# Running the first expert layer on lists of tokens in place of all tokens

**Trace summary.** One profiled execution on the slowest core, in us unless ns is written; L12 is line 12 of the kernel. 1 busy time (PEld: TensorE's weight loads), 2 busy tenths in 40 slices (PEclk: granted clock), 3 DMA queues, 4 the chain that ended last, 5 costly groups with the idle time before them and its releaser, 6 DMA issues. The chain is left out here.

```text
span 4418.6 us, 98145 instructions
## 1 busy us (share of the span) xinstructions
PE 3746.2 (85%) x38180; PEld 2049.0 (46%) x38180; DVE 3217.2 (73%) x4905; ACT 2715.3 (61%) x5216; POOL 615.0 (14%) x1602
## 2 busy tenths in 40 slices
PE   3659999999999979999957698999999975889337
PEld 2434444444444448888845233333333323555236
DVE  6569999999999955555565798899999968554414
ACT  3538888878888853333336487788888872443135
POOL 3001111111111100000000000000000000443254
PEclk9879999999999979999979799999999987995568
DMA  4863333333323210000029524423323214110113
GB/s 156 266 171 59 59 57 53 63 55 54 64 51 65 53 59 1 0 0 0 0 67 273 123 56 87 93 48 61 57 51 60 48 41 130 41 41 28 73 26 95
DMA packets 309636, 307.82 MB, mean 70 GB/s; under 512 B 34854, under 2 KB 248810, under 8 KB 308328
## 3 DMA queue, kind: packets, MB, share of 16 engines
q1 hardware_dynamic: 305128, 298.43, 29.4%
q0 software_dynamic: 4096, 3.74, 0.3%
HBM read 181.09 MB, written 124.56 MB: 69 GB/s over the span
## 5 line engine op out<-in xcount | busy, mean ns | idle before, releaser
L863 ACT ACTIVATE arenaA<-psum 128x512 f32<-128x512 f32 (+2 forms) x3840 | 2031.1, 580 | 628.1 <-PE psum L766 393.8
L887 DVE TENSOR_REDUCE mp<-psum 128x2 f32<-128x802 f32 x2048 | 1967.0, 991 | 201.3 <-PE psum L718 152.9
L718 PE MATMUL psum<-kst,arenaA 48*128 48x401 bf16 x4096 | 1012.8, 345 | 135.8 <-DVE mp L887 74.9
L766 PE MATMUL psum<-arenaA,kst 51*128 51x256 bf16 (+1 forms) x6656 | 1069.5, 274 | 17.0 <-DMA arenaA<-mrow 15.5
L807 PE MATMUL psum<-arenaA,arenaB 128*32 128x256 f32 x13312 | 1069.1, 393 | 2.4 <-ACT osb L871 2.3
L766 PEld LDWEIGHTS psum<-arenaA,kst 51*128 51x128 bf16 (+1 forms) x6656 | 404.9, 97 | 652.6 <-ACT arenaA L863 550.3
L718 PEld LDWEIGHTS psum<-kst,arenaA 48*128 48x128 bf16 x4096 | 310.2, 94 | 338.4 <-DVE mp L887 229.0
L807 PEld LDWEIGHTS psum<-arenaA,arenaB 128*32 128x32 f32 x13312 | 262.8, 108 | 339.2 <-issue 172.3
L1327 ACT ACTIVATE arenaB<-psum,stat 128x512 f32<-128x512 f32 x256 | 175.9, 687 | 358.7 <-PE psum L1282 358.7
L1398 DVE SCALAR_TENSOR_TENSOR arenaB<-psum,stat,arenaB 128x512 f32<-128x512 f32 x256 | 191.5, 748 | 281.2 <-ACT arenaB L1327 272.4
L891 DVE TENSOR_REDUCE mps<-psum 128x6 f32<-128x768 f32 x256 | 245.3, 959 | 129.7 <-PE psum L729 127.6
(11 more groups left out here) (219 smaller groups left out, 4289.1 us busy)
## 6 DMA issues: line engine op xcount, KB each, us to landing
kx_d<-arenaB SPq DMA_DIRECT2D x96, 400.2 KB
kst<-kx_d SPq DMA_DIRECT2D x256, 150.1 KB
kst<-kx_d SPq DMA_DIRECT2D x256, 100.1 KB
vx_d<-arenaB SPq DMA_DIRECT2D x32, 768.0 KB
arenaB<-vx_d SPq DMA_DIRECT2D x32, 768.0 KB
arenaB<-in_ctxT SPq DMA_DIRECT2D x32, 400.2 KB, 5.3
kst<-kx_d SPq DMA_DIRECT2D x256, 50.0 KB
qs_d<-arenaB SPq DMA_DIRECT2D x48, 256.0 KB, 3.4
```

The source lines that it names most:

```text
L718: return pe.matmul(psum[:, bank, 0:SC], qst[rows, g, hp, qt * P:(qt + 1) * P], kst[rows, g, hp, k0:k0 + SC], start=True, stop=True)
L766: last = pe.matmul(ps[:, hp, :], kst[rows, g, hp, t * P:t * P + m], qst[rows, g, hp, :], start=True, stop=True)
L863: act.activation(p_ring[0:m, grp % 4, 2 * e:2 * e + 2, 0:n], psum[0:m, t_bank(c, q, u, e), 0:2 * n].rearrange("p (j q) -> p j q", j=2), AC ...
L887: dve.tensor_reduce(mp[:, par, qt, hp:hp + 3:2, quarter], psum[:, bk:bk + 2, 0:SC], AX.X, ALU.max, negate=True).then_inc(s.s_free, 1)
```

**Old kernel.**

| what | value |
|---|---|
| median of 3 runs | 4411.38 us (4376.97 to 4412.38) |
| the profiled execution, its time / its span | 4420.33 us / 4418.6 us |
| busy in the span: TensorE, VectorE, ScalarE, GpSimd | 85%, 73%, 61%, 14% |
| mean granted TensorE clock, share of full speed | 0.913 |
| stage b's Gelu (L1327), 256 instructions, mean of one | 687 ns |
| stage b's bias and product (L1398), 256 instructions, mean of one | 748 ns |
| stage e's scatter to the lists, 64 indirect DMAs, busy | 62.4 us |

**Reference program.**

```python
probs = softmax(einsum('bsd,ed->bse', x, router_w))      # E = 8
token_probs, probs_idx = top_k(probs, 2)
gates = sum(token_probs[..., None] * one_hot(probs_idx, E), -2)
def body(acc, params):                                   # for each of the 8 experts
    w1w, w1b, w2w, w2b, wgw, wgb, g = params
    y = gelu(einsum('bsd,fd->bsf', x, wgw) + wgb)        # D = 128, F = 512
    h = y * (einsum('bsd,fd->bsf', x, w1w) + w1b)
    out = einsum('bsf,df->bsd', h, w2w) + w2b
    return (acc + out * g[..., None], None)
# the layer's input is layernorm(x); its result is added to x
```

**Patch.** Stage b is rebuilt on lists. `xb_d` holds a region of 4,096 rows for each of the eight experts; during stage a it is filled with a row that marks a slot as empty, in ten DMAs. After the gates GpSimd scatters each token to two regions with 64 indirect DMAs, as in stage e. VectorE computes a table of 23 tiles of 512 rows (at most 8,192 / 512 + 7 are needed), with the expert and the first row of each. Each engine then reads the expert of a tile into a register and uses it as an index into the weights, and the sync engine reads the row for the load. Each tile is transposed on TensorE, its weights are split into high and low parts anew, its outputs are scaled on ScalarE and scattered to `ye_d` by four indirect DMAs, and at the end `ye_d` is loaded and added to `x`. The chunks of all tokens, the gates' transposes and the product of gates and output biases are gone. The constant rows of `kst` are set again in stage c, as the tile now holds the output biases in between.

```diff
+        xb_d = scratch("xb_d", [E * TOK + 512, RW], F32)
...
-            if c.name == "a":
-                for tile in (kst, kss):
+            if c.cross:
+                for tile in (kst, kss)[0:c.ns]:
...
+                if c.name == "a" and q % 5 == 4 and q < 5 * FILLS:
+                    n = slice(26 * (q // 5), 26 * (q // 5) + 26)
+                    sp.dma_start(xb_d.rearrange("(p n) w -> p n w", p=P)[:, n],
+                                 fill[:, :].unsqueeze(1).to_broadcast([P, 26, RW])).then_inc(filled_b, 16)
...
-        def ffn_pe(pe, c):
...
+                link(tt(t_n, src[:, TILES - 1, :], tot[:, TILES - 1, :], ALU.add))
...
+            if not c.capacity:
+                pack_table(dve, link)
...
+            pool.wait_ge(c.filled, c.fills)
             for t in range(TILES):
                 for j in range(2):
-                    pool.indirect_dma_start(xe_d, bass.IndirectOffsetOnAxis(slot_of[:, j, t:t + 1], 0), xr[:, t, :], None,
-                                            bounds_check=E * CAP - 1, oob_is_err=False).then_inc(s.sent, 16)
+                    pool.indirect_dma_start(c.lists, bass.IndirectOffsetOnAxis(slot_of[:, j, t:t + 1], 0), xr[:, t, :], None,
+                                            bounds_check=E * c.region - 1, oob_is_err=False).then_inc(s.sent, 16)
...
+        BT = 2 * TOK // 512 + E - 1
...
+        def pack_table(dve, link):
+
...
+            past = r_m[:, 0:BT, :]
+            link(dve.tensor_tensor(past, ordinal[:, 0:BT].unsqueeze(2).to_broadcast([P, BT, E]),
+                                   src.unsqueeze(1).to_broadcast([P, BT, E]), ALU.is_ge))
+            link(dve.tensor_reduce(t_e, past, AX.X, ALU.add))
...
+            link(dve.tensor_scalar(tab_e, t_e, float(E - 1), None, ALU.min))
+            link(dve.tensor_scalar(t_j, t_j, 512.0, None, ALU.mult))
+            link(dve.scalar_tensor_tensor(t_j, t_e, float(TOK), t_j, ALU.mult, ALU.add))
+            link(dve.tensor_scalar(tab_row, t_j, float(E * TOK), None, ALU.min))
...
+        def expert_of(eng, t):
+
+            return eng.value_load(tab_e[0:1, t:t + 1], min_val=0, max_val=E - 1)
...
+        def pack_sp(sp, c):
+            s = c.pk
+            sp.wait_ge(c.ls.sent, 16 * 2 * TILES)
+            for t in range(BT):
+                r = t % 4
+                if t >= 4:
+                    sp.wait_ge(s.turned, t - 3)
+                    sp.wait_ge(s.row, t - 3)
+                at = sp.value_load(tab_row[0:1, t:t + 1], min_val=0, max_val=E * TOK)
+                sp.dma_start(pt_x[:, r], xb_d[bass.ds(at, 512)].rearrange("(h p) w -> p h w", p=P)).then_inc(s.loaded[r], 16)
+            for r in range(2):
+                sp.wait_ge(s.scattered[r], 64 * ((BT - r + 1) // 2))
+            rows = ye_d.rearrange("(t p j) c -> p t j c", p=P, j=2)
+            for i in range(4):
+                sp.dma_start(yl[:, 8 * i:8 * i + 8], rows[:, 8 * i:8 * i + 8]).then_inc(yl_loaded[i], 16)
...
+        def pack_pe(pe, c):
+            s = c.pk
+
+            def turn(t):
+                r = t % 4
+                pe.wait_ge(s.loaded[r], 16 * (t // 4 + 1))
+                if t >= 2:
+                    pe.wait_ge(s.xlo, t - 1)
+                for h in range(4):
+                    last = pe.transpose(psum[:, 6 + t % 2, h * P:(h + 1) * P], pt_x[:, r, h, 0:C], ident[:, :])
+                last.then_inc(s.turned, 1)
+
...
+            def ups(t, k):
+                q = FC * t + k
+                if k == 0:
+                    pe.wait_ge(s.xlo, t + 1)
+                pe.wait_ge(s.wlo, q + 1)
+                if q >= 2:
+                    pe.wait_ge(s.y, q - 1)
+                up(t, k, 0, s.g)
+                if q >= 2:
+                    pe.wait_ge(s.h, q - 1)
+                up(t, k, 1, s.u)
+
+            def down(t, k, e):
+                q = FC * t + k
+                pe.wait_ge(s.h, q + 1)
+                if k == 0 and t >= 2:
+                    pe.wait_ge(s.sum, t - 1)
+                for h in range(4):
+                    last = pe.matmul(psum[:, 4 + t % 2, h * C:(h + 1) * C], pt_h[q % 4][:, h * P:(h + 1) * P],
+                                     w_out[:, bass.ds(e, 1), k, :].rearrange("p e c -> p (e c)"), start=(k == 0 and h == 0),
+                                     stop=(k == FC - 1), skip_group_check=True)
+                last.then_inc(s.o, 1)
+
+            turn(0)
+            was = None
+            for t in range(BT):
+                e = expert_of(pe, t)
+                for k in range(FC):
+                    ups(t, k)
+                    if k == 1 and t + 1 < BT:
+                        turn(t + 1)
+                    if k:
+                        down(t, k - 1, e)
+                    elif t:
+                        down(t - 1, FC - 1, was)
+                was = e
+            down(BT - 1, FC - 1, was)
...
+        def pack_act(act, c):
+            s = c.pk
+
...
+            def w_high(t, k, e):
+                if t:
+                    act.wait_ge(s.u, FC * (t - 1) + k + 1)
+                act.activation(wh[:, k, :, :].unsqueeze(2), raw(k, e), ACT.Copy).then_inc(s.whi, 1)
+
...
+            def scale(t):
+                r = t % 2
+                act.wait_ge(s.sum, t + 1)
+                act.wait_ge(s.row, t + 1)
+                if t >= 2:
+                    act.wait_ge(s.scattered[r], 64 * (t // 2))
+                for h in range(4):
+                    act.activation(pt_out[:, r, h, :], pt_sum[:, r, h, :], ACT.Copy, scale=pt_gain[:, t % 4, h:h + 1])\
+                       .then_inc(s.out, 1)
+
...
+            for t in range(BT):
+                for k in range(FC):
+                    q = FC * t + k
+                    act.wait_ge(s.g, q + 1)
+                    if k == 0:
+                        act.wait_ge(s.bias, t + 1)
+                    if q >= 2:
+                        act.wait_ge(s.h, q - 1)
+                    act.activation(pt_y[q % 2], psum[:, q % 2, :], ACT.Gelu, bias=pt_bias[:, t % 2, 0, k:k + 1]).then_inc(s.y, 1)
+                    if k == 0 and t + 1 < BT:
+                        e = expert_of(act, t + 1)
+                        bias(t + 1, e)
+                    if t + 1 < BT:
+                        w_high(t + 1, k, e)
+                    if k == 1 and t + 1 < BT:
+                        x_high(t + 1)
+                    if k == 2 and t:
+                        scale(t - 1)
+            scale(BT - 1)
...
+        def pack_dve(dve, c):
+            s = c.pk
+
...
+            def w_low(t, k, e):
+                dve.wait_ge(s.whi, FC * t + k + 1)
+                dve.tensor_tensor(wl[:, k, :, :].unsqueeze(2), raw(k, e), wh[:, k, :, :].unsqueeze(2), ALU.subtract)\
+                   .then_inc(s.wlo, 1)
+
...
+            def total(t, e):
+                dve.wait_ge(s.o, FC * (t + 1))
+                if t >= 2:
+                    dve.wait_ge(s.out, 4 * (t - 1))
+                dve.tensor_tensor(pt_sum[:, t % 2], psum[:, 4 + t % 2, :].rearrange("p (h c) -> p h c", h=4),
+                                  b2f[:, one(e), :].to_broadcast([P, 4, C]), ALU.add).then_inc(s.sum, 1)
+
...
+            for t in range(BT):
+                for k in range(FC):
+                    q = FC * t + k
+                    dve.wait_ge(s.u, q + 1)
+                    dve.wait_ge(s.y, q + 1)
+                    if k == 0:
+                        dve.wait_ge(s.bias_up, t + 1)
+                    if q >= 4:
+                        dve.wait_ge(s.o, q - 3)
+                    dve.scalar_tensor_tensor(pt_h[q % 4], psum[:, 2 + q % 2, :], pt_bias[:, t % 2, 1, k:k + 1], pt_y[q % 2],
+                                             ALU.add, ALU.mult).then_inc(s.h, 1)
+                    if k == 0:
+                        if t:
+                            total(t - 1, was)
+                        was = e
+                        if t + 1 < BT:
+                            e = expert_of(dve, t + 1)
+                            bias_up(t + 1, e)
+                    if t + 1 < BT:
+                        w_low(t + 1, k, e)
+                    if k == 1 and t + 1 < BT:
+                        x_low(t + 1)
+                    if k == 2 and t + 1 < BT:
+                        slots(t + 1)
+            total(BT - 1, was)
...
+        def pack_pool(pool, c):
+            s = c.pk
+            for t in range(BT):
+                pool.wait_ge(s.row, t + 1)
+                pool.wait_ge(s.out, 4 * t + 4)
+                for h in range(4):
+                    pool.indirect_dma_start(ye_d, bass.IndirectOffsetOnAxis(pt_row[:, t % 4, h:h + 1], 0), pt_out[:, t % 2, h, :],
+                                            None, bounds_check=2 * TOK - 1, oob_is_err=False).then_inc(s.scattered[t % 2], 16)
```

More of the change, by code:

```diff
@@ L601, in attn_cfg @@
                 o_evac, o_chain = sem(n + "_o_evac"), sem(n + "_o_chain")
[L602 to L606, removed]
+                v_copied = sem(n + "_v_copied")
+            if c.cross:
```

(214 more changed lines are left out.)

190 lines of the change are left out of this document (51 added, 139 removed).

**Effect.** The edit saved 5.3% of the run time.

| | before | after |
|---|---|---|
| median | 4394.18 us (4376.85 to 4412.38, 4 runs) | 4155.74 us (4145.87 to 4189.59, 4 runs) |
| the profiled execution, its time / its span | 4420.33 / 4418.6 us | 4145.87 / 4143.8 us |
| mean granted TensorE clock there | 0.913 | 0.908 |

The ratio is 0.9471, 95% interval [0.9395, 0.9546]: 238 us less.

The account below looks back on a forecast made before the run. The prediction took TensorE to set stage b's pace, before and after. It summed 333 - 87 - 26 - 15 = 205 us less, giving 4205 us, between 4150 and 4270, with chance 0.93 of faster by over 1%.

Parts of the forecast that it names:

- The pace of a step: Stage b's steps: TensorE stays the limit at 2.28 us a step, so 92 steps take 210 us.
- The price of a tile: Stage b's tiles: four transposes and a register read on every engine, 1.3 us a tile; with a slow starting clock, 40 us.
- What lies ahead of the first step: Stage b, gates to first load: 112 us as in stage e, against about 25 us now, so 87 us added.
- The end of the stage: Stage b after its last scaling: scatter, load and addition take 26 us as in stage e, all new.
- Fills and constants: Stages a and c: some 102 us of fill transfers mostly hidden, 15 us added with the constants set anew in c.
- The rival that it would end slower: Register reads cost 6 us a tile more (138 us), fills delay stage a by 102 us: about 4,430 us; slower, chance 0.04.

**Why the prediction was right in its direction, and which of its terms were off.**

The main cause is the number of steps: 92 in place of 256, at the same pace of 2.28 us. Each has six matmuls of 512 columns and, in the trace, eight of the way back. Stage b's steps fell from 586.1 to 221.9 us, and TensorE was busy for all but 0.2 us of them. With 64 tiles in place of 23 (the added ones repeat the last tile's work), which makes 256 steps again, and all else of the change kept, the steps took 614.2 us and the kernel 4580.81 us, more than the 4401.74 us of the kernel before measured beside it.

- **The pace of a step (forecast: 2.28 us, TensorE the limit).** Held. ScalarE and VectorE took on the weight splits and the scaling and went from 38% and 52% of the steps' time to 62% and 64%, still under TensorE's 100%.
- **The price of a tile (forecast: 1.3 us for transposes and register reads, and a slow start, together 40 us).** This term failed by its size. The 1.3 us was an estimate from no row, and no run shows it. The tiles start 9.53 to 9.57 us apart, which is 4 x 2.28 plus some 0.45 us, and the trace has the 0.45 at the transposes: the spacing of two products there is 1.95 us in place of 1.50. From the last step of a tile to the first of the next it is 1.50 as within a tile, so the reads of the expert into registers cost nothing that the spacing shows. The first tile took 10.56 us, 1.0 more, as its first 4 us ran at half of the clock. So the steps took 222 us, not 250, and the saving was 364 us, not 333.
- **What lies ahead of the first step (forecast: 87 us more, as the last stage, on lists already, takes 112 us from its gates to its first load, and stage b took about 25 us).** Measured 87.2 us, but that the two agree so closely is luck: the stretch took 115.5 us, as the first tile, landed after 113.0 us, still had to be transposed and split, and stage b had taken 28.4 us. The two omissions of some 3 us cancel. The chain of 64 indirect DMAs itself took 81.6 us from the start of the first to the end of the last in both stages.
- **The end of the stage (forecast: 26 us, read from the last stage).** Held: the stretch took 25.9 us, 24.6 more than before.
- **Fills and constants (forecast: 15 us in all).** Mis-sized: 27 us. The fills of the lists with empty rows cost stage a 10.0 us, in two places only, where one of 1,716 KB stood right ahead of two loads of the attention's values and a small load behind those came late; with pieces of half the size stage a ended at 1606.7 us, as before (1608.4). The constants cost 17.4 us, and not by their length on GpSimd as such: two multiplications of 8 elements per partition on VectorE stood still until GpSimd's memsets ended. With the experts' output biases in another buffer, and so no memset there, the stretch fell from 80.0 to 62.4 us. This price could have been read ahead: at the start of the kernel before, the same multiplications took 9.61 and 8.40 us beside the same memsets.
- **The rival that it would end slower (register reads that hold the engines in step, and fills that delay stage a by 102 us).** The first half of it cost nothing; of the second, the mechanism was there and cost a tenth.

The forecast of 205 us less stood on 333 saved by the steps, less 87 ahead of them, 26 behind them and 15 for fills and constants. The stretches that the change touches came to 364.2 - 87.2 - 24.6 - 27.4 = 225 us, and with the small differences of the rest 227.5 us. So the sum came within 23 us because two misses offset each other in part: 31 us too little on the steps, and 12 us too little on fills and constants. The medians differ by 238 us. The 47 us by which the two profiles differ beyond the 227.5 us lie in the self-attention stage, which the change doesn't touch: it ran at half of TensorE's clock for its last 150 us in the profile of before and not in that of after, and the changed kernel, profiled again, had this stage at 476.6 us in place of 441.2.

**What to carry to other kernels.**

A stage that one engine fills without gaps can be forecast by counting: here the steps that went were worth their pace, and the steps that stayed kept it, as the other engines had room for the new work. A stage of the same kernel that already works in the new way gave the price of the serial parts (scatter, first load, last load) to within 4 us; what it doesn't give are the side effects elsewhere, and here those were a memset that moved next to another engine's first small instructions and a large DMA ahead of small urgent ones on one queue. When a change moves an instruction to another place, look for a place where it already stands beside the same neighbours: the memsets' price was in the trace of before. Before two profiles are subtracted, cut them into stages: a stage that the change doesn't touch tells how much of the difference may be the clock's.

**What the runs showed of the hardware.**

A VectorE multiplication of 8 elements per partition took 9.51 us in place of 0.17: it stood still until GpSimd's memset, which had started before it, ended, while reductions beside the memsets took their usual 1.21 to 1.22 us, and a subtraction with two operands from SBUF its usual 1.23. The Trainium skill, SBUF — State Buffer, section "Who interferes with whom", says that VectorE and GpSimd share a port pair as an exclusive lock, that `tensor_scalar` can take a mode that needs it and is then blocked for the whole of a GpSimd instruction that was issued first, that `tensor_reduce` on trn2 never contends, and that a `tensor_tensor` with two inputs in SBUF contends with a GpSimd instruction that reads SBUF, not with one that only writes it, as a memset does. The trace agrees with the last three: 9.51 and 8.40 us, 1.21 to 1.22, and 1.23. That the multiplication took this mode isn't seen in the trace.

The issue of a DMA behind a large one held the sync engine for long: behind a fill of 1,716 KB two loads of 768 and 32.5 KB took 6.77 and 5.94 us to issue, behind one of 858 KB 2.72 and 4.50, and with no fill ahead of them, in the kernel before, 0.43 and 1.50.

TensorE's granted clock fell from full to half for 10 us at a wait of 2.2 us, in a stage where it was busy for 19.15 of the 20 us ahead, so that a wait of 2.2 us cost 6.1. And one and the same program had the last part of its self-attention stage at 0.98 of full speed in one execution and at 0.62 in another, with about the same matmuls. What decides this stayed open: the stage took 488.4 us in the trace of before, and 439.6, 441.2, 442.2, 476.6 and 479.8 us in the five traces of the changed kernel and its variants.
